# Another order of VectorE, ScalarE and TensorE in the first group of a mixture of experts

## What was changed

VectorE takes low parts 3, 4 and 5 of the first group, and three of the weighted additions, in front of phase 1 of the last gate, which was followed by most of them before. ScalarE takes the sixth gelu (number 5) in front of the second bias terms. TensorE takes the two outputs of expert 1 in front of hidden tile 6, and the first output of expert 2 in front of hidden tile 7. Nothing is computed that was not computed before.

```diff
@@ ScalarE, unit_3_first @@
                 gelu(U, 4)
+                gelu(U, 5)
                 make_bias_terms(U, 1)
-                gelu(U, 5)
                 gelu(U, 6)
                 gelu(U, 7)
@@ VectorE, unit_3_first @@
                 gelu_low(U, 2)
-                add_expert_to(U, 0, 0)
+                gelu_low(U, 3)
                 copy_logits(NB - 1)
                 make_gate(1, 0)
-                gelu_low(U, 3)
+                gelu_low(U, 4)
+                add_expert_to(U, 0, 0)
+                add_expert_to(U, 0, 1)
+                add_expert_to(U, 1, 0)
+                gelu_low(U, 5)
+                make_gate(1, 1)
                 xT_low(3 * NB - 1, NB - 1)
-                make_gate(1, 1)
-                gelu_low(U, 4)
-                add_expert_to(U, 0, 1)
-                gelu_low(U, 5)
-                add_expert_to(U, 1, 0)
+                make_gate(1, 2)
                 gelu_low(U, 6)
-                make_gate(1, 2)
+                add_expert_to(U, 1, 1)
                 gelu_low(U, 7)
-                add_expert_to(U, 1, 1)
                 make_gate(1, 3)
                 add_expert_to(U, 2, 0)
                 add_expert_to(U, 2, 1)
@@ TensorE, unit_3_first @@
                 expert_in(U, 5)
                 gate_logits(NB - 1)
                 expert_out_to(U, 0, 1)
-                expert_in(U, 6)
                 expert_out_to(U, 1, 0)
                 expert_out_to(U, 1, 1)
+                expert_in(U, 6)
+                expert_out_to(U, 2, 0)
                 expert_in(U, 7)
-                expert_out_to(U, 2, 0)
                 expert_out_to(U, 2, 1)
```

## What the kernel has to compute

```python
raw = softmax(x @ w_gate)
top_vals, top_idx = top_k(raw, 2)
w = softmax(top_vals)
comb = zeros((t, 4)).at[arange(t)[:, None], top_idx].add(w)
hmid = gelu(einsum('td,edi->tei', x, we1) + be1)
eout = einsum('tei,eid->ted', hmid, we2) + be2
out = einsum('te,ted->td', comb, eout)
```

## Where the time went without the edit

| | before |
|---|---|
| time, median of 3 runs | 1400.88 us (1400.71 to 1403.68) |
| the profiled execution | 1402.32 us, span 1400.3 us |
| TensorE (PE) busy | 1372.7 us, 98% |
| VectorE (DVE) busy | 1153.1 us, 82% |
| ScalarE (ACT) busy | 949.6 us, 68% |
| GpSimd (POOL) busy | 414.1 us, 30% |

### Its profile

One profiled execution on the slowest core, in us unless ns is written; L12 is line 12 of the kernel. 1 busy time (PEld: TensorE's weight loads), 2 busy tenths in 40 slices (PEclk: granted clock), 3 DMA queues, 4 the chain that ended last, 5 costly groups with the idle time before them and its releaser, 6 DMA issues.

```text
span 1400.3 us, 33558 instructions
## 1 busy us (share of the span) xinstructions
PE 1372.7 (98%) x9299; PEld 1244.6 (89%) x9299; DVE 1153.1 (82%) x3151; ACT 949.6 (68%) x3348; POOL 414.1 (30%) x510
## 2 busy tenths in 40 slices
PE   8999999999999999999989999999999999999997
PEld 7888888888888888888879999999999999898896
DVE  7787777777777777877888888888888888888788
ACT  6777776776776776777756666666666666666774
POOL 4334333333333333565531111111111111111654
PEclk9999999999999999999999999999999999999999
DMA  4212112111112112222244444444444444442012
GB/s 151 85 63 70 53 62 72 52 62 73 52 62 73 52 62 81 79 82 79 83 129 136 134 126 130 130 133 135 132 131 135 135 128 132 120 113 70 26 37 69
DMA packets 77593, 130.58 MB, mean 93 GB/s; under 512 B 10960, under 2 KB 17392, under 8 KB 77552
## 3 DMA queue, kind: packets, MB, share of 16 engines
q1 hardware_dynamic: 77408, 130.00, 30.3%
q10 hardware_dynamic: 144, 0.07, 0.0%
HBM read 26.22 MB, written 4.19 MB: 22 GB/s over the span
## 4 chain that ended last, share of the span: by engine, by line
PE 90%; DVE 4%; ACT 2%; issue 2%; DMA 1%; POOL 0%; SPq 0%; ACTq 0%; DVEq 0%
PE ps_proj L1900 23%; PE ps_proj L1867 13%; PE ps_y L2005 12%; PE ps_tr L1963 7%; PE ps_s L1949 6%; PE ps_s L1945 6%; PE ps_o L1992 5%; PE ps_o L1976 4%; PE ps_tr L1917 4%; PE ps_proj L2047 3%; PE ps_o L1978 2%; PE ps_o L2073 1%; PE ps_tr L2073 1%; PE ps_s L2019 1%; DVE qkT_low L1124 1%
## 5 line engine op out<-in xcount | busy, mean ns | idle before, releaser
L1192 DVE TENSOR_SCALAR probs<-probs,inv_sum 128x256 f32<-128x256 f32 (+1 forms) x512 | 171.0, 376 | 9.1
L712 ACT ACTIVATE probs<-probs,neg_max 128x128 f32<-128x128 f32 (+1 forms) x256 | 114.0, 452 | 94.8 <-DVE neg_max L1181 94.7
L425 POOL CAST w_high<-w_stage (+1 forms) x64 | 39.9, 624 | 430.8 <-DMA w_stage<-in_weights 430.8
L1867 PE MATMUL ps_proj<-xq_high,w_high 128*128 128x256 f32 x512 | 156.8, 306 | 0.0
L2005 PE MATMUL ps_y<-w_high,oT_high 128*128 128x256 f32 (+1 forms) x512 | 149.9, 293 | 1.4 <-DVE oT_low L1204 0.4
L703 ACT ACTIVATE scratch<-ps_proj 128x128 f32<-128x128 f32 x504 | 132.3, 285 | 26.5 <-PE ps_proj L1900 26.5
L1867 PE MATMUL ps_proj<-xq_low,w_high 128*128 128x256 f32 x512 | 144.8, 283 | 0.0
L1867 PE MATMUL ps_proj<-xq_high,w_low 128*128 128x256 f32 x512 | 144.6, 282 | 0.0
L2005 PE MATMUL ps_y<-w_high,oT_low 128*128 128x256 f32 (+1 forms) x512 | 144.2, 282 | 0.0
L2005 PE MATMUL ps_y<-w_low,oT_high 128*128 128x256 f32 (+1 forms) x512 | 144.2, 282 | 0.0
L457 POOL TENSOR_TENSOR rstd_qk<-meansq,minus_half 128x4 f32<-128x4 f32 x128 | 134.1, 1048 | 10.0
(11 more groups left out here) (235 smaller groups left out, 4545.9 us busy)
## 6 DMA issues: line engine op xcount, KB each, us to landing
w_stage<-in_weights SPq DMA_DIRECT2D x64, 256.0 KB, 2.6
scratch<-rot_a SPq DMA_DIRECT2D x128, 128.0 KB, 2.3
base_sum<-rot_b SPq DMA_DIRECT2D x128, 128.0 KB, 2.3
xq_high<-xT_high SPq DMA_DIRECT2D x63, 256.0 KB, 2.3
xq_low<-xT_low SPq DMA_DIRECT2D x63, 256.0 KB, 2.4
xv_high<-xT_high SPq DMA_DIRECT2D x63, 256.0 KB, 2.3
xv_low<-xT_low SPq DMA_DIRECT2D x63, 256.0 KB, 2.4
res<-in_x SPq DMA_DIRECT2D x14, 256.0 KB, 2.8
```

The source lines that it names most:

```text
L712: last = act.activation(probs[:, h, t, 0:n], src, ACT.Exp, scale=1.0 if layer == 0 else -1.0, bias=neg_max[:, h, t:t + 1], accum_out=row_s ...
L1192: last = dve.tensor_scalar(probs[:, h, t, 0:n], probs[:, h, t, 0:n], inv_sum[:, h, t:t + 1], None, ALU.mult)
L1867: last = pe.matmul(ps_proj[i % 2][:, hh * T:(hh + 1) * T], w_part[w][:, lo:lo + D], xq_part[a][:, c], start=(hh == 0 and n == 0), stop=(n ...
```

## Timing with the edit

About level: a run takes 0.23% less time than it did.

| | before | after |
|---|---|---|
| time, median of 12 runs each | 1401.47 us (1399.84 to 1403.68) | 1398.2 us (1396.83 to 1399.73) |
| span of the profiled execution | 1400.3 us | 1395.0 us |
| from the gate logits of the last batch row but one to the end | 100.08 us | 98.23 us |
| TensorE's wait ahead of the output of expert 2, first group | 2.90 us | none |

The ratio is 0.9977, with a 95% interval of 0.9969 to 0.9985: 2.1 to 4.3 us less, 3.2 us in the middle. The two spans differ by 5.3 us, of which 1.85 us lie in that stretch and 3.45 us ahead of it, where both programs have the same instructions in the same order.

A forecast was written before the change was run, and what follows sets the result against it. TensorE was taken to bound the changed stretch, gapless except for one 2.90 us wait. Net gain 2.9 - 0.5 - 0.5 = 1.9 us, so 1400.88 - 1.9 = 1399.0 us, range 1397.4 to 1400.9.

The forecast's parts named there:

- The stall goes wholly: TensorE's 2.90 us wait before the first group's expert 2 output vanishes; sixth low part ends near 1313.2 us, wanted near 1314.
- The price of the earlier sixth gelu: Sixth gelu and its cast delay the second bias terms, hence GpSimd's sums and second power, by 1.3 us (0.67 + 0.63).
- the predicted way to the other side: Delayed power holds VectorE before the last gate step; next group's new waits outweigh 2.90 us: about 1401.5 us; slower 0.07.
- Low parts 7 and 8 late by 0.5 us: VectorE works beside GpSimd's sums; they end near 1321 to 1322 us: some 0.5 us new TensorE wait at expert 3 output.
- Another 0.5 us in the next group: In the next group ScalarE's gelus have little slack behind the bias terms: another 0.5 us lost.

## Looking back

### Why the prediction was right in sign and range, and low in size

The prediction was a gain of 1.9 us (1399.0 us, from 1397.4 to 1400.9), most likely within 0.2%. Measured was 1398.2 us: in the range, but 3.2 us under its before, 0.23%, just past the bound. The gain has two parts: 1.85 us from a stall of TensorE that the new order removes, less the waits that it brings, and, by an estimate, about 1.4 us from a clock that no longer falls behind that stall. The prediction had the first part only.

**The main cause.** Before, TensorE stood 2.90 us ahead of the output of expert 2, because VectorE's sixth low part sat behind a gate step that waited 2.18 us for GpSimd's power and then ran beside GpSimd's additions. (The pass of 1.63 us that the prediction gives to the sixth low part was the fifth; the sixth took 0.68 us and ended at 1318.42 us.) With the new order the sixth ends at 1309.84 us, 0.7 us before TensorE uses it. The stretch from the gate logits to the end went from 100.08 to 98.23 us, and 98.26 us in a second trace. By TensorE's starts the sum closes: 3.16 us removed (the stall and its slow restart), 0.20 us back ahead of the output of expert 3 and 1.09 us back in the second group, which leaves 1.87 us. That this is so near to the predicted 1.9 us is luck in part: the prediction put 2.9 us for the 3.16 and 1.0 us for the 1.29 that came back.

**The stall goes wholly: right.** The prediction placed the low part's end near 1313.2 us and its use near 1314 us on before's scale. The trace of before is 3.45 us later at the gate logits, and with that added they came at 1313.3 and 1314.0 us.

**The price of the earlier sixth gelu: oversized.** The prediction took it as a part of what removes the stall, and priced it as a delay of the bias terms, sums and second power by 1.3 us. With it alone undone the stretch took 99.37 us against 98.23 us, so it earns 1.14 us net: without it VectorE, which now has nothing else to do there, stands 1.50 us for the high part. With it undone the power ended at 1317.07 us, in a trace that reaches the gate logits 0.06 us later, and with it at 1317.35 us: the line delays the power by 0.3 us and not by 1.3. The power was not waited for, with little to spare: VectorE came to the step that needs it at 1317.45 us. So the predicted way to the other side, a last gate step held by the power, did not come about. With VectorE's order changed alone, TensorE had a new stall of 1.22 us and the stretch gained 0.60 us.

**Low parts 7 and 8 late by 0.5 us, as VectorE works beside the bias sums: right place, oversized.** It was 0.20 us. **Another 0.5 us in the next group: right place, undersized, and another engine.** It was 1.09 us. The prediction blamed ScalarE's little slack behind its bias terms; the gelu that TensorE waited for had stood 2.82 us for VectorE's low part. VectorE was late because its passes over two tensors ran long beside GpSimd's additions. With those additions cut to 4 of 512 columns (the rest of that bias left out) the passes fell from 0.96, 1.54, 1.69 and 1.27 us to 0.17, 0.69, 0.58 and 0.17 us, the wait went, and the stretch took 96.94 us. The Trainium skill states on "SBUF — State Buffer", under "Who interferes with whom", that a VectorE instruction with two SBUF inputs contends with a GpSimd instruction that reads SBUF, over an interface that the two engines share, and that the order of issue decides which of them blocks. By that rule a 16-element pass should end with the addition beside it, and the trace of the changed kernel agrees: 1311.54 us and 1311.50 us. It does not agree for the power, which reads SBUF too: a low part that began 1.04 us into the power's 2.94 us took 0.69 us, no longer than alone, and there the measurement decides.

**A term that was missing: the clock.** In one of four traces of before the granted clock fell to 1.2 GHz right behind the stall, for 3.36 us, and the stretch took 101.53 us instead of 100.1 us; in neither trace of the changed kernel did it fall. The timed runs show how often. Their mean granted clock was 0.9970 before (82 runs) and 0.9982 with the change (23 runs). One such fall lowers the mean by 0.0012, so as an estimate before had one more of them per execution, at 1.45 us each, or about 1.4 us. With the 1.85 us that makes about 3.3 us, where 3.2 us was measured (2.1 to 4.3). That the stall is what lets the clock fall is shown by filling it with products of the identity that nothing uses, with no order changed: the mean granted clock was 0.9982 with 20 products and 0.9980 with 13. With 13, which fit the stall and left the traced stretch at 100.07 us, the time was about 1.1 us less (2.4 us less to 0.1 us more). With VectorE's order changed alone, which leaves TensorE a stall of 1.22 us in place of the 2.90 us, the mean was 0.9983, and the time fell by 2.4 us where the stretch gained 0.60 us.

**What stays open.** The timed runs give one mean clock each and not the place of a fall. In 23 of the 82 runs of before it was 0.996 or lower, which speaks for more than one fall, and no trace has two: one has a fall behind the stall, one a fall near 733 us, and two have none. A small gain in the unchanged part is not excluded either. It ended at 1297.07 to 1300.22 us in four traces of before and at 1296.77 and 1297.94 us in two of the changed kernel.

### What to carry to other kernels

When a late instruction is moved ahead of a wait, move its producers with it: one gelu in front of the bias terms was worth 1.14 us of 1.85 us here. Before reckoning what a vector engine will do in a rearranged stretch, lay GpSimd's additions beside it, since a 16-element pass took 0.17 us alone and up to 1.27 us next to one. Judge a change of a few microseconds by the stretch that it touches, in more than one trace: two executions of one kernel differed by 2.35 us ahead of it (1300.22 against 1297.87 us). And when the timing says more than the stretch, compare the mean granted clock of the timed runs: 0.9970 against 0.9982 was worth about 1.4 us here, by an estimate.

### What the runs showed of the hardware that was not expected

- Idle time of TensorE can cost twice. Behind a stall of 2.91 us the granted clock was 0.50 for 3.36 us in one execution, and matmuls of 0.28 us took 0.41 us; behind the same stall of 2.90 us it stayed at 1.00 in three others. Behind a wait of 2.09 us near 730 us it fell in one execution; in the second trace of before the wait there was 1.62 us, and the clock stayed at 1.00. Over the timed runs the mean granted clock was 0.9970 with the stall, 0.9982 with it filled by 20 unused products and 0.9982 with it gone.
- A float32 product of 128 columns is two matmul instructions: 20 of them appear as 40 in 4.62 us, 0.12 us each, and 13 as 26 in 3.06 us.
- A VectorE pass over 128x16 elements, 0.17 us alone, took 0.96 and 1.27 us beside GpSimd's additions of 128x512, each time until an addition had ended. Beside GpSimd's power over 128x16, of 2.94 us, a VectorE pass over 128x512 took 0.69 us, no longer than alone.
